# VectorE's products and comparison as scalar-and-tensor instructions, one per tile, in a graph layer's edge loop

## The edit

The comparison and every product of a pair are written as scalar-and-tensor instructions: (in0 op0 scalar) op1 in1, with a scalar that leaves in0 as it is. The two products of the vector part (`dot` and the vector part of `prod`), each one instruction of 192 columns for both tiles before, become two of 96 columns, one for each tile. The products of the scalar part were one instruction per tile and stay so. The comparison stays one instruction for both tiles. Semaphores are signalled at the same points, by the last instruction of each product.

```diff
             def make_hot(n, cols):
-                return nc.vector.tensor_tensor(hot[:, n], iota_f[:].unsqueeze(1).to_broadcast([P, 2, P]),
-                                               rel[:, cols].unsqueeze(2).to_broadcast([P, 2, P]), ALU.is_equal)
+                return nc.vector.scalar_tensor_tensor(out=hot[:, n], in0=iota_f[:].unsqueeze(1).to_broadcast([P, 2, P]),
+                                                      scalar=0.0, in1=rel[:, cols].unsqueeze(2).to_broadcast([P, 2, P]),
+                                                      op0=ALU.add, op1=ALU.is_equal)
+
+            def product(to, a, b):
+                return nc.vector.scalar_tensor_tensor(out=to, in0=a, scalar=1.0, in1=b, op0=ALU.mult, op1=ALU.mult)
...
                 gv = G[:, n, :, S:D].rearrange("p j (c u) -> p j c u", c=3)
-                nc.vector.tensor_tensor(dot[:, h], gv, wts[:, n, :, 1:4, S:MID], ALU.mult).then_inc(dot_done, 1)
-                op = nc.vector.tensor_tensor(prod[:, n, :, 1:4, S:MID], gv,
-                                             wts[:, n, :, 0:1, S:MID].to_broadcast([P, 2, 3, V]), ALU.mult)
+                for j in range(2):
+                    op = product(dot[:, h, j], gv[:, j], wts[:, n, j, 1:4, S:MID])
+                op.then_inc(dot_done, 1)
+                for j in range(2):
+                    op = product(prod[:, n, j, 1:4, S:MID], gv[:, j],
+                                 wts[:, n, j, 0:1, S:MID].to_broadcast([P, 3, V]))
                 if h:
                     op.then_inc(idx_free, 1)
                 for j in range(2):
-                    op = nc.vector.tensor_tensor(prod[:, n, j, :, 0:S], wts[:, n, j, :, 0:S],
-                                                 G[:, n, j, 0:S].unsqueeze(1).to_broadcast([P, 4, S]), ALU.mult)
+                    op = product(prod[:, n, j, :, 0:S], wts[:, n, j, :, 0:S],
+                                 G[:, n, j, 0:S].unsqueeze(1).to_broadcast([P, 4, S]))
                 op.then_inc(g_free, 1)
```

## The computation

```python
h = maximum(layernorm(x), 0)
x1s, x1v = ...                      # linear mixes of h, gated by node scalars
weight = silu(edge_attr_10 @ W_fc1) @ W_fc2          # [E, 192]
w0, w1, w2, w3 = weight[:, :64], weight[:, 64:128], weight[:, 128:160], weight[:, 160:]
gs, gv = x1s[src], x1v[src]
e_s, e_v = edge_attr_4[:, :1], edge_attr_4[:, 1:]
mid0a = w0 * gs * e_s
mid0b = w3 * (einsum('euc,ec->eu', gv, e_v) / sqrt(3))
mid1a = w1[:, :, None] * gs[:, :, None] * e_v[:, None, :]
mid1b = w2[:, :, None] * gv * e_s[:, :, None]
agg = segment_sum(concat(mid0a, mid0b, mid1a, mid1b), dst) / 4
out = x + mix(agg) + mix(h)         # linear mixes, gated by node scalars
```

## The kernel as it stood

| | before |
|---|---|
| time, median of 3 runs | 2259.01 us (2254.72 to 2261.13) |
| profiled execution | 2258.97 us |
| its span | 2257.2 us |
| TensorE matmul busy | 2142.2 us (95%) |
| ScalarE busy | 1854.1 us (82%) |
| VectorE busy | 1745.0 us (77%), 5505 instructions |
| GpSimd busy | 1580.8 us (70%) |

### One profiled run, no edit

The page is one execution under the profiler, slowest core; times in us unless marked ns, Lnnn a source line. Parts: engine busy times, 40 slices in busy tenths (PEclk is TensorE's granted clock), DMA queues, the critical chain, the costliest instruction groups (busy, mean ns, idle before and its releaser), DMA issues. The chain is left out here.

```text
span 2257.2 us, 67160 instructions
## 1 busy us (share of the span) xinstructions
PE 2142.2 (95%) x10121; PEld 1485.9 (66%) x10122; DVE 1745.0 (77%) x5505; ACT 1854.1 (82%) x7078; POOL 1580.8 (70%) x1595
## 2 busy tenths in 40 slices
PE   7979999999999999999999999999999999999998
PEld 7956666665666666666666666666666666666665
DVE  8847777777777777877778777887788777878776
ACT  5868888888888888888888888888888888878875
POOL 1057777777777777777777777777777777767663
PEclk9979999999999999999999999999999999999999
DMA  5523332333333333333333333333333333333322
GB/s 174 159 63 68 68 69 68 70 70 71 72 74 72 76 76 75 74 76 77 74 77 75 74 80 74 75 76 76 79 77 74 76 80 75 75 73 77 78 69 58
DMA packets 252918, 176.33 MB, mean 78 GB/s; under 512 B 147965, under 2 KB 223462, under 8 KB 252894
## 3 DMA queue, kind: packets, MB, share of 16 engines
q0 software_dynamic: 75792, 129.45, 23.4%
q1 hardware_dynamic: 147792, 30.28, 6.8%
q10 hardware_dynamic: 29310, 16.31, 2.5%
HBM read 159.80 MB, written 16.05 MB: 78 GB/s over the span
## 5 line engine op out<-in xcount | busy, mean ns | idle before, releaser
L391 POOL DMA_INDIRECT G<-x_table,idx x1568 | 1570.9, 1002 | 586.5 <-issue 375.2
L461 ACT ACTIVATE work<-bank_b,attr 128x96 f32<-128x96 f32 x6272 | 1518.9, 399 | 347.8 <-ACTq L219 339.7
L890 PE MATMUL bank_c<-work 128*128 128x384 f32 x3136 | 1186.8, 498 | 41.8 <-PEq L219 31.9
L890 PEld LDWEIGHTS bank_c<-work 128*128 128x128 f32 x3136 | 548.0, 190 | 352.4 <-issue 171.7
L819 PEld LDWEIGHTS bank_b<-wfc,hid 128*128 128x128 f32 x3148 | 546.3, 190 | 241.3 <-issue 88.4
L819 PE MATMUL bank_b<-wfc,hid 128*128 128x192 f32 x3148 | 647.6, 329 | 25.0 <-PEq L219 24.9
L719 DVE TENSOR_TENSOR work<-work,G 128x256 f32<-128x256 f32 x1568 | 594.7, 420 | 0.0
L713 DVE TENSOR_TENSOR dot<-G,work 128x192 f32<-128x192 f32 x784 | 279.3, 356 | 330.1 <-DVEq L219 291.1
L704 DVE TENSOR_TENSOR work<-iota_f,rel 128x256 f32<-128x256 f32 x785 | 328.5, 418 | 14.1 <-DVEq L219 13.1
L723 DVE TENSOR_REDUCE work<-dot 128x64 f32<-128x192 f32 x784 | 285.4, 364 | 0.0
L714 DVE TENSOR_TENSOR work<-G,work 128x192 f32<-128x192 f32 x784 | 277.6, 354 | 0.0
(11 more groups left out here) (89 smaller groups left out, 662.9 us busy)
## 6 DMA issues: line engine op xcount, KB each, us to landing
G<-x_table,idx POOLq DMA_INDIRECT x1568
lens<-in_len_T SPq DMA_DIRECT2D x396, 20.0 KB
xin<-in_x SPq DMA_DIRECT2D x14, 560.0 KB, 5.1
x_table<-nodes SPq DMA_DIRECT2D x14, 560.0 KB, 3.3
xw<-in_x ACTq DMA_DIRECT2D x98, 80.0 KB
out<-outs ACTq DMA_DIRECT2D x97, 80.0 KB
idx<-in_src_q SPq DMA_DIRECT2D x396, 2.0 KB
attr<-in_attr_q SPq DMA_DIRECT2D x394, 8.0 KB
```

What stands on the lines that cost most here:

```text
L391: pool.indirect_dma_start(out=G[:, n, j, :], out_offset=None, in_=x1, in_offset=bass.IndirectOffsetOnAxis(ap=idx[:, s, h * 2 + j:h * 2 + j ...
L461: op = nc.scalar.activation(wts[:, r, j, c, :], bank_b[h][:, col:col + MID], ACT.Copy, scale=attr[:, s, 2 * h + j, c:c + 1])
L890: op = nc.tensor.matmul(bank_c[:, bass.ds(q, 1), 0:FEAT].rearrange("p o f -> p (o f)"), hot[:, n, j, :], prod[:, n, j].rearrange("p c f -> ...
```

## Timing with the edit

The kernel now needs 3.9% more time.

The changed kernel takes 2344.95 us (median of four runs, 2342.76 to 2347.88), beside 2259.39 us for the kernel before: 1.0386 times as long, 95% interval 1.0374 to 1.0398, some 86 us slower. The profiled execution's span went from 2257.2 to 2341.0 us.

The account below looks back on a forecast made before the run. The prediction took TensorE to bound the edge loop, with nearly all of VectorE's added time hidden in its idle time. To the 2259 us before it added 3 us of leakage: 2262 us, range 2251 to 2284.

Parts of the forecast that it names:

- The form costs nothing: VectorE's comparison and scalar products: over 1120 columns 1318 ns as scalar-and-tensor against 1308 ns plain, so they keep their times.
- The price of the split on VectorE: Two vector products cut by tile: halves of about 260 ns, 520 instead of 356, at most 0.32 us a pair.
- VectorE's added time is hidden: Edge loop: the added 0.32 us a pair stays under VectorE's mean wait of 0.42 us; 3 us leak through.
- The way to the slower side: Pairs where a window ends: VectorE without idle time passes 0.32 us to TensorE in 97 windows, about 31 us, 2290 us.
- TensorE sets the pace: Edge loop: TensorE, busy 485.3 of 500 us, bounds it; VectorE waits for ScalarE, which TensorE's second map feeds.

## Afterwards

### Why the prediction was wrong

**What it said.** 2262 us, no change that can be measured: TensorE paces the loop, the new form costs nothing, the split adds at most 0.32 us a pair to VectorE, and that fits into VectorE's idle 0.42 us a pair. Measured: 2344.95 us, 1.0386 times the time before (1.0374 to 1.0398).

**The form costs nothing: right.** With the new form alone, the two vector products left whole, in the comparison and the scalar products, the kernel took 2263.03 us, a ratio of 1.0006 (0.9995 to 1.0018). A 256-column product took 422 ns in the new form and 420 ns in the old one. With the split but plain products the kernel took 2338.91 us, 6 us less than with both; what that remainder is stays open.

**The price of the split on VectorE: right as a bound.** A 96-column half takes 253 to 256 ns (estimated 260), and VectorE's busy time rose by 94 us (1745.0 to 1838.9), 0.12 us a pair.

**VectorE's added time is hidden: right in the main, 8.4 us against the 3 us forecast.** With half of the gathers left out in both kernels, so that GpSimd has time to spare, the change moved the time from 2187.04 to 2195.44 us. The way to the slower side that the prediction named, pairs at a window's end that pass VectorE's added time on to TensorE (31 us, 2290 us), was thus not where the 86 us came from.

**TensorE sets the pace: the step that failed.** The prediction took the engine with the largest busy share, 485 of 500 us, for the only pacer. GpSimd's gathers stand in no term of its sum: without a reason they were taken to keep their length and to have time to spare. But about 0.305 us stand ahead of every gather even when nothing is awaited, and 380 us of busy time + 377 gathers x 0.305 us = 495 of the 500 us: GpSimd was nearly full. The prediction also put VectorE's waits down to ScalarE and TensorE. In the kernel before, 227 of the 501 first products that waited started 0.20 to 0.30 us behind the landing of a gather and 96 right behind ScalarE; in the changed kernel it was 339 of 520 and 18. Halving the gathers of the unchanged kernel made it 75 us faster, so the gathers already set part of its pace. Whatever makes a gather longer thus makes the kernel longer.

**The main cause.** The change makes the gathers longer: the same 1568 gathers took 1706.1 us instead of 1570.9. GpSimd's idle time before them fell by 52 us (586.5 to 534.5), and the 83 us that are left are the growth of the span (2257.2 to 2341.0 us). Of the 135 us, 131 lie in gathers of over 1.35 us, 225 after against 42 before; 222 of the 225 began in a pair that VectorE had started with no pause (under 50 ns) behind the one before. All 225 ended 0.89 to 0.93 us after the start of the reduction behind the products, where a free gather takes 0.95 us in all. So they were held while products and comparison, with two tensor inputs each, followed one another, and let go about when the first instruction with one tensor input began. With a drain before each pair of the changed kernel no gather of over 1.35 us was left, the gathers took 1601.9 us, and the time fell by 44 us to 2301.03 us although every pair began after a pause.

The split is not special in this. With plain tensor-tensor products, split, the gathers took 1705.0 us. The unchanged kernel with an unrelated one-input reduction at the end of each pair took 2336.87 us, its gathers 1708.0 us. All three make a pair with no pause behind it last 1.96 to 2.00 us instead of 1.87. In the kernel before about as many pairs run without a pause (283, 264 after), but few of their gathers start at a moment at which they are held. In pairs with no pause of the kernel before, 91 gathers started 0.75 to 0.90 us behind the first product, and none was long; 41 started at 0.55 to 0.65 us, and 26 were. In the changed kernel 170 started at 0.55 to 0.70 us, and 168 were long, as were all 34 at 0.80 to 0.85 us; from 1.15 us on none of 93 was. A held gather also sets the start of the next, 0.305 us behind its end: 124 of the 225 came right behind another long one, but 16 of the 42 before.

The first theory, that six two-input products in a row hold a gather longer than four, was half right. The row is what a gather is held for: with a one-input reduction put into the row of the changed kernel, 192 of its 222 long gathers ended 0.89 to 0.92 us after the start of that reduction. But their number did not fall, as they now began about the comparison ahead of the pair, and the kernel took 2371.15 us; and four products in a row, as in the unchanged kernel with the reduction at the end, held 196.

By the Trainium skill, "SBUF — State Buffer", section "Who interferes with whom", a VectorE instruction with two SBUF inputs contends with a GpSimd instruction that reads SBUF, and the order of issue decides which one blocks the other. The traces agree in this: a gather reads its row numbers from SBUF, and all 42 and 225 long ones ended 0.89 to 0.93 us after the start of a one-input instruction. They show more in this: the gather that began 0.60 us into a pair was held through what was left of one product and through two more, so for longer than one instruction; and in pairs begun after a pause the mean gather of the changed kernel took 997 ns.

**What stays open.** Why a gather is held to the end of the row in a pair with no pause, and mostly not in one begun after a pause, the traces do not tell; with the reduction in the row of the changed kernel, 24 of the 222 long gathers neither began in a pair with no pause nor ran into one. That the longer pair moves the gathers' starts to moments at which they are held was not tried by moving them alone. The nearest to it is the unchanged kernel with half of the gathers: VectorE's instructions have the same forms and times within 3 ns, the gathers' starts are others, and 204 of 784 gathers were long, against 42 of 1568.

### What to carry to other kernels

Before a busy share is read as slack, add the fixed gap ahead of each instruction: 76% busy with 377 gathers in 500 us was an engine with 5 us to spare. A change on one engine can be paid on another whose instructions nobody edited; after a change, compare the mean time of those instructions (here 1002 against 1088 ns). When a small lengthening costs much more than its own busy time, halve the load of the suspected pacer in both kernels and see whether the difference stays.

### What the runs showed of the hardware that was not expected

- A scalar-and-tensor instruction and a plain tensor-tensor one cost the same: 422 and 420 ns at 256 columns, 418 and 418 ns for the comparison.
- GpSimd's indirect gather of 128 rows takes 0.95 us, with some 0.305 us between two of them at best, so 1.25 us a tile; 1568 of them fill 1960 us.
- The same gather took up to 2.0 us when it began in a pair that VectorE had started with no pause, and 2.3 to 2.5 us in three cases that began shortly before such a pair. A drain on VectorE before each pair shortened the mean gather of the changed kernel from 1088 to 1022 ns and the kernel from 2344.95 to 2301.03 us.
- In every kernel here that has gathers of over 1.35 us all of them, 42 in the kernel before and 225 in the changed one, ended 0.89 to 0.93 us after VectorE started a reduction, an instruction with one tensor input; a reduction added between the products became such a point, for 192 of 222.
- A reduction of 96 columns that nothing depends on, about 0.13 us for a pair with no pause behind it, made the unchanged kernel 3.4% slower.
